# One pool of seven PSUM banks, masks of four chunks on TensorE, and new places for the last chunk's side work

## The edit

All banks but bank 3 become one pool, out of which pieces, scores, projections, values' projections, transposes and half outputs take the bank that was used longest ago in the plan (a piece of 512 keys still needs two neighbours, unless it is taken by halves). `plan()` itself now records the bank of each item (`HOME`), and each item waits for whoever read its bank last, by one semaphore for each kind of reader. In the last chunk banks 4, 5 and 7 are kept for the side work. The masks of chunks 0, 1, 2 and 5 are added by TensorE. The places of the last chunk's side work and the constants of `plan()` are new.

```diff
-BANKS = 3
...
-LIFT_LEAD, K_LEAD, Q_LEAD = 11289, 23774, 30458
+LIFT_LEAD, K_LEAD, Q_LEAD = 14771, 23532, 24797
...
-LAST_AT = (0, -1, 0, 1, 1, 1, 2, 3, 3, 3, 4, 6, 8, 10, 11, 12, 15, 16, 14, 19, 19, 19, 19, 20, 21, 21, 22)
+LAST_AT = (0, -6, 0, 0, 1, 1, 2, 2, 2, 2, 4, 5, 3, 7, 9, 11, 13, 15, 15, 17, 18, 17, 19, 19, 21, 22, 22)
...
-EARLIER, LATER = {"waiting": 414, "urgent": 304, "piece": 166, "score": 18, "pv": 25}, 87
-WAKE_TIME, WAKE_MARGIN, LATER_FRONT, SPACING = 215, 100, -114, 5345
-MASKED = (0,)
-BEHIND, LEAD = 3929, 1474
-PIECE_BANKS = (4, 5, 6, 7)
-MORE_BANK = 6
+EARLIER, LATER = {"waiting": 423, "urgent": 641, "piece": 160, "score": 29, "pv": 25}, 2168
+WAKE_TIME, WAKE_MARGIN, LATER_FRONT, SPACING = 215, 100, 572, 363
+MASKED = (0, 1, 2, 5)
+BEHIND, LEAD = 610, 4655
+HEADS_BANK = 3
+BANKS = tuple(bank for bank in range(8) if bank != HEADS_BANK)
+TURN_BANK, SUM_BANKS = 4, (5, 7)
+TURN_BANKS = (TURN_BANK, 6)
...
-def choose(item, turn):
+def choose(item, banks, turn):
 
-    single = sorted(PIECE_BANKS, key=turn)
+    single = sorted(banks, key=turn)
     if banks_of(item) == 1:
         return single[:1]
     if by_half(item):
         return sorted(single[:2])
-    return list(min(zip(PIECE_BANKS, PIECE_BANKS[1:]), key=lambda banks: max(map(turn, banks))))
+    return list(min(((a, a + 1) for a in banks if a + 1 in banks), key=lambda pair: max(map(turn, pair))))
...
-    banks = {b: [0.0, b] for b in range(BANKS)}
-    piece_banks = {b: [0.0, b] for b in PIECE_BANKS}
-    turns = itertools.count(BANKS + 1)
+    banks = {b: (0.0, k) for k, b in enumerate(BANKS)}
+    home = {}
+    turns = itertools.count(len(BANKS))
...
+    def best(item=("one",)):
+        closing = s_next >= CHUNK_FIRST[-1]
+        return choose(item, [b for b in BANKS if not closing or b != TURN_BANK and b not in SUM_BANKS], banks.get)
 
     def bank_ready():
-        return banks[next_bank()][0]
+        return banks[best()[0]][0]
 
-    def take_bank(free=None):
-        b = next_bank()
-        banks[b] = [free, next(turns)]
-        return b
+    def take_bank(item, free, b):
+        home.setdefault(item, []).append(b)
+        banks[b] = (free, next(turns))
...
+READERS = ("exp", "front_dve", "front_act", "act", "dve")
+READ, AFTER, MADE, reads = {}, {}, {}, dict.fromkeys(READERS, 0)
...
         def wait_free(engine, item):
 
-            if item in HOME:
-                for mark in filter(None, AFTER[item]):
-                    engine.wait_ge(*read_by(mark))
-            else:
-                engine.wait_ge(*free_for(item))
+            for mark in filter(None, AFTER[item]):
+                engine.wait_ge(*read_by(mark))
```

More of the change, by code:

```diff
@@ L259, in dma @@
         return queue_free + 700
-    def next_bank():
-        return min(banks, key=lambda b: banks[b][1])
+    def best(item=("one",)):
+        closing = s_next >= CHUNK_FIRST[-1]
+        return choose(item, [b for b in BANKS if not closing or b != TURN_BANK and b not in SUM_BANKS], banks.get)
     def bank_ready():
-        return banks[next_bank()][0]
-    def take_bank(free=None):
-        b = next_bank()
-        banks[b] = [free, next(turns)]
-        return b
+        return banks[best()[0]][0]
+    def take_bank(item, free, b):
+        home.setdefault(item, []).append(b)
+        banks[b] = (free, next(turns))
     def needs(n, item):
@@ L277, in needs @@
         return first, ("lift", "k", kc, d) if g == 0 and kc < LIFTED else ("stack", oc, kc)
[L279 to L283, removed]
     def piece_cost(item):
@@ L330, in do_job @@
     def do_job(k):
-        ready = job_ready(k)
+        ready, own = job_ready(k), best()[0]
         item = jobs.pop(k)
@@ L357, in do_job @@
                     ask(n)
-        take_bank(at)
+        take_bank(item, at, own)
     def gives_chunks(oc, i):
@@ L392, in piece_ready @@
             return None
-        return max([done[a] for a in asks] + [piece_banks[oldest(queue[p_next][1])[0]][0]])
+        return max([done[a] for a in asks] + [banks[best(queue[p_next][1])[0]][0]])
     def do_piece():
@@ L400, in do_piece @@
         masks = item[4] == item[3] // 2 and n in MASKED
-        own = oldest(item)
+        own = best(item)
         half = PE_COLUMN * (item[-1] + 2 * P * masks)
-        at = [pe(ready, half), pe(piece_banks[own[-1]][0], half)]
+        at = [pe(ready, half), pe(banks[own[-1]][0], half)]
         if by_half(item):
@@ L408, in do_piece @@
         for k, b in enumerate(own):
-            take_piece_bank(b, free[min(k, len(free) - 1)] if len(own) > 1 else free[-1])
+            take_bank(item, free[min(k, len(free) - 1)] if len(own) > 1 else free[-1], b)
         flat.append(item)
@@ L428, in do_score @@
         credit += rate() * weight[s] * count / HG
+        own = best()[0]
         at = act_on(pe(score_ready(), max(PE_COLUMN * cols, LOAD_WEIGHTS * count)), cols)
-        take_bank(at)
+        take_bank(("scores", s, heads_done // count), at, own)
         flat.extend(("scores", s, heads_done + k) for k in range(count))
@@ L443, in fixed @@
             cost, columns = {"turn_pair": (220, 2 * P), "shift": (110, P), "sums": (430, 4 * HG * VW)}[item[0]]
-            take_bank(act_on(pe(bank_ready(), cost), columns))
+            b = best()[0]
+            take_bank(item, act_on(pe(banks[b][0], cost), columns), b)
         elif item[0] == "half_out":
-            b = oldest(item)[0]
-            take_piece_bank(b, on("dve", pe(piece_banks[b][0], 860), 690))
+            b = best()[0]
+            take_bank(item, on("dve", pe(banks[b][0], 860), 690), b)
         flat.append(item)
@@ L538, in plan @@
     flat += [item for _, item in waiting]
-    return flat + after, clock["pe"]
-ORDER, END = plan()
+    return flat + after, home, clock["pe"]
+ORDER, HOME, END = plan()
 START = ORDER.index(("scores", 0, 0))
@@ L550 @@
     if use != ("sums", len(SECTIONS) - 1))}
[L552 to L556, removed]
-EXPS = [BANK_USE["scores", s, HG // together(s) - 1] + 1 for s in range(NSTEP)]
-FRONT_KINDS = ("lift", "proj", "v", "shift")
-OTHER_KINDS = ("weights", "piece", "sums", "half_out", "turn_heads", "turn_deq")
@@ L563 @@
[L563 to L568, removed]
+EXPS = [BANK_USE["scores", s, HG // together(s) - 1] + 1 for s in range(NSTEP)]
+ON_BANKS = ("lift", "proj", "v", "shift", "weights", "piece", "sums", "half_out", "turn_pair", "turn_heads", "turn_deq")
@@ L571, in reader @@
+MAKERS = ("front", "other")
+LAST_SUMS = ("sums", len(SECTIONS) - 1)
 def reader(item):
+    if item in BANK_USE:
+        return "exp"
+    if item[0] in ("lift", "proj", "v", "shift"):
+        return "front_dve" if item[0] == "lift" else "front_act"
     late = item[0] in ("turn_heads", "turn_deq") and item[1] >= EARLY
     return "act" if late or item[0] in ("weights", "sums") else "dve"
-HOME, READ, AFTER, READS = {}, {}, {}, {"dve": 0, "act": 0}
-used = {bank: (k - len(PIECE_BANKS), None) for k, bank in enumerate(PIECE_BANKS)}
@@ L596 @@
-LAST_IN_MORE = [item for item in OTHERS if item[0] in ("piece", "half_out") and MORE_BANK in HOME[item]][-1]
-assert all(ORDER.index(("half_out", k)) < ORDER.index(("split", len(CHUNKS) - 1)) for k in range(QB // PAIR))
+READERS = ("exp", "front_dve", "front_act", "act", "dve")
+READ, AFTER, MADE, reads = {}, {}, {}, dict.fromkeys(READERS, 0)
+used, made_by, late_banks = dict.fromkeys(BANKS), {"front": 0, "other": 0}, itertools.cycle(TURN_BANKS)
+for item in ORDER:
+    use = ("scores", item[1], item[2] // together(item[1])) if item[0] == "scores" else item
+    if item[0] == "attn_x" and item[1] < PAIR:
+        AFTER[item] = [used[SUM_BANKS[item[1]]]]
+    if use in AFTER or item[0] not in (*ON_BANKS, "scores"):
+        continue
+    if use not in HOME:
+        early = use[0] == "weights" or use[0] in ("turn_heads", "turn_deq") and use[1] < EARLY
+        HOME[use] = [TURN_BANK if early else next(late_banks)]
+    own, who = HOME[use], reader(use)
+    halves = 2 if by_half(use) else 1
+    AFTER[use] = [used[bank] for bank in own]
+    if who == "exp":
+        READ[use] = [(who, BANK_USE[use] + 1)]
+    else:
+        READ[use] = [(who, reads[who] + half + 1) for half in range(halves)]
+        reads[who] += halves
+        maker = "front" if who.startswith("front") else "other"
+        made_by[maker] += halves if len(own) > 1 else 1
+        MADE[use] = maker, made_by[maker]
+    for half, bank in enumerate(own):
+        used[bank] = READ[use][half if len(own) > 1 and halves > 1 else -1]
@@ L617, in build @@
         psum = ctx.enter_context(nc.psum_tensor("psum", [P, 8, CH], F32))
-        o_ps = psum[:, BANKS, :]
+        o_ps = psum[:, HEADS_BANK, :]
         idle_ps = o_ps
@@ L684, in build @@
         queries_in = [sem(f"queries_in{n}") for n in range(len(CHUNKS))]
-        front_made, piece_made = sem("front_made"), sem("piece_made")
-        front_read = [sem(f"front_read{bank}") for bank in range(BANKS)]
-        bank_read = {who: sem(f"bank_read_{who}") for who in ("dve", "act")}
```

(25 more changed lines are left out.)

## The computation

```python
score = jnp.einsum('bhqd,bhkd->bhqk', Q, K) / jnp.sqrt(jnp.float32(d))
score = score - NEG * (1.0 - causal)
weights = jax.nn.softmax(score, axis=-1)
attn = jnp.einsum('bhqk,bhkd->bhqd', weights, V)
x = _layernorm(x + merge_heads(attn) @ ow)
...
xq, xs = _mx_quantize(x2)      # block maximum / 7.5 as scale, nearest FP6 value
wq, ws = _mx_quantize(w2)
out = (xq * xs[..., None]).reshape(x2.shape) @ (wq * ws[..., None]).reshape(w2.shape).T + bias
x = _layernorm(x + out)
```

## Baseline

| | before |
|---|---|
| time, median of 3 (range) | 332.0 us (331.68 to 333.57) |
| the profiled execution, its own time | 332.72 us |
| its span on the slowest core (core 5); all cores | 330.9 us; 326.2 to 330.9 us |
| TensorE busy | 315.9 us (95%) |
| VectorE busy | 247.1 us (75%) |
| ScalarE busy | 188.6 us (57%) |
| GpSimd busy | 95.1 us (29%) |
| chain that ended last: PE, DVE, POOL | 78%, 13%, 3% |
| granted TensorE clock, core 5 | 0.983 |
| TensorE, values waiting for GpSimd's cut | 2.2 us in 5 waits |
| weight loads of scores waiting for an exponential, 48 to 265 us | 20.3 us in 41 waits |
| weight loads of pieces waiting for a maximum, 48 to 265 us | 15.7 us in 35 waits |

### Its profile

The page is one execution under the profiler, slowest core; times in us unless marked ns, Lnnn a source line. Parts: engine busy times, 40 slices in busy tenths (PEclk is TensorE's granted clock), DMA queues, the critical chain, the costliest instruction groups (busy, mean ns, idle before and its releaser), DMA issues.

```text
span 330.9 us, 5622 instructions; the slowest of 8 cores (326.2 to 330.9 us)
## 1 busy us (share of the span) xinstructions
PE 315.9 (95%) x1982; PEld 190.5 (58%) x1982; DVE 247.1 (75%) x491; ACT 188.6 (57%) x384; POOL 95.1 (29%) x126
## 2 busy tenths in 40 slices
PE   6899999999999999999999999999999899999693
PEld 2367766556656455666555566665555566666462
DVE  6605589999887887798678878876888859646764
ACT  1442332664667776585787668666856458557213
POOL 9830322434242001425100142400003334214332
PEclk9999999999999999999999999999999899999689
DMA  6993265827709100020870000000000000000001
GB/s 93 303 236 99 111 110 118 126 81 105 117 8 129 17 4 0 2 48 4 135 200 2 0 2 1 3 2 2 0 0 3 2 2 0 2 35 32 3 0 63
DMA packets 12700, 18.19 MB, mean 55 GB/s; under 512 B 1792, under 2 KB 6400, under 8 KB 12672
## 3 DMA queue, kind: packets, MB, share of 16 engines
q1 hardware_dynamic: 12672, 17.83, 26.1%
HBM read 8.65 MB, written 3.15 MB: 36 GB/s over the span
## 4 chain that ended last, share of the span: by engine, by line
PE 78%; DVE 13%; POOL 3%; DMA 2%; issue 1%; ACT 1%; SPq 0%; POOLq 0%; DVEq 0%
PE psum L1016 20%; PE psum L1046 20%; PE psum L1067 18%; PE psum L955 6%; PE psum L968 4%; DVE tops L1359 3%; DVE psum L1354 2%; DMA xqT<-in_xq_t 2%; PE psum L981 2%; POOL probs L1495 2%; PE psum L1114 2%; PE psum L1077 1%; PE psum L1144 1%; PE psum L1103 1%; PE psum L1120 1%
## 5 line engine op out<-in xcount | busy, mean ns | idle before, releaser
L1224 ACT ACTIVATE probs<-psum 128x512 f32<-128x512 f32 (+4 forms) x302 | 151.4, 558 | 65.7 <-PE psum L1046 62.5
L1359 DVE TENSOR_REDUCE tops<-psum 128x2 f32<-128x1024 f32 (+1 forms) x104 | 120.8, 1200 | 37.8 <-PE psum L1016 27.1
L1046 PE MATMUL psum<-q_st,k_st 128*128 128x512 f32 (+7 forms) x432 | 109.9, 346 | 0.0
L1016 PE MATMUL psum<-k_st,q_st 126*128 126x512 f32 (+1 forms) x320 | 101.0, 400 | 1.4 <-DVE tops L1359 0.7
L1046 PEld LDWEIGHTS psum<-q_st,k_st 128*128 128x128 f32 x432 | 70.7, 191 | 44.5 <-ACT probs L1224 24.8
L1495 POOL TENSOR_TENSOR probs<-probs,cut 128x256 uint32<-128x256 uint32 x64 | 48.3, 765 | 112.5 <-ACT probs L1224 110.0
L1067 PE MATMUL psum<-probs,v_st 128*17 128x512 f32 (+7 forms) x864 | 74.8, 439 | 2.4 <-POOL probs L1495 2.2
L1354 DVE CUSTOM_DVE_ANT_0 psum<-psum,edge 128x256 f32<-128x256 f32 (+1 forms) x112 | 59.2, 586 | 13.8 <-PE psum L1016 13.7
L1016 PEld LDWEIGHTS psum<-k_st,q_st 126*128 126x128 f32 x320 | 54.2, 189 | 26.2 <-DVE tops L1359 11.8
L1067 PEld LDWEIGHTS psum<-probs,v_st 128*17 128x17 f32 x864 | 17.0, 96 | 28.8 <-ACT probs L1224 12.6
L1474 POOL TENSOR_TENSOR parts_k<-w_fT,parts_k 128x512 fp32r<-128x512 f32 x8 | 10.2, 1277 | 30.9 <-ACT w_fT L1172 30.9
(11 more groups left out here) (86 smaller groups left out, 219.9 us busy)
## 6 DMA issues: line engine op xcount, KB each, us to landing
k_st<-parts_k SPq DMA_DIRECT2D x21, 256.0 KB, 5.8
q_st<-q_parts SPq DMA_DIRECT2D x42, 64.0 KB, 2.6
xT<-in_x_t SPq DMA_DIRECT2D x4, 512.0 KB, 9.1
q_parts<-parts_q SPq DMA_DIRECT2D x4, 512.0 KB, 4.5
xqT<-in_xq_t SPq DMA_DIRECT2D x2, 512.0 KB, 10.2
x_res<-in_x_own SPq DMA_DIRECT2D x1, 1024.0 KB, 9.2
out<-x_res SPq DMA_DIRECT2D x3, 256.0 KB, 2.2
k_st<-parts_k SPq DMA_DIRECT2D x6, 64.0 KB, 2.1
```

What stands on the lines that cost most here:

```text
L1016: last = nc.tensor.matmul(part_of(item, half, keys), q_st[:TOP_ROW, n % QBUFS, p, half, at:at + P], k[:TOP_ROW, pair, kc * CH:kc * CH + ke ...
L1046: last = nc.tensor.matmul(slot(use)[:, 0, at * cols:(at + 1) * cols], k[:, pair, kb * P:(kb + 1) * P], q_st[:, n % QBUFS, p, half, columns ...
L1224: nc.scalar.activation(probs[:, s % PROBS, h + 1 - n:h + 1, columns(s)], slot(use)[:, 0, :n * cols].rearrange("p (h q) -> p h q", h=n), AC ...
L1359: nc.vector.tensor_reduce(top, both_of(item, keys), AX_X, ALU.max).then_inc(freed(item)[0], 1)
```

## On the chip

New time over old: 0.9896, so faster.

| | before | after |
|---|---|---|
| time, median (range without one disturbed execution) | 332.51 us (331.68 to 333.57) | 329.24 us (328.50 to 330.25) |
| ratio after / before, 95% interval | | 0.9896 [0.9853, 0.9939] |
| the profiled execution, its own time | 332.72 us | 328.88 us |
| its span on the slowest core; all cores | 330.9 us; 326.2 to 330.9 | 327.1 us; 325.0 to 327.1 |
| granted TensorE clock, lowest to highest core | 0.983 to 1.000 | 0.995 to 1.000 |

The kernel became about 1% faster, 3.3 us between the medians. The lines that answer to the rows of before, all of the kernel after. First the windows of its slowest core, core 1, against the earlier trace rows: window, us, busy us of each engine (instructions), granted clock, DMA.

What follows compares the result with a forecast made beforehand. TensorE was taken to bound the middle, not always at its own pace, since its matmuls wait for banks. From 332 us, minus 9 (masks and pool), minus 1 (last chunk), plus 5.6 (mask matmuls): about 327.5 us, range 321.5 to 333.

Steps and rivals of the forecast that it cites:

- The middle of the kernel: 48 to 265 us: TensorE matmuls wait for banks held by maxima or exponentials; VectorE's maxima hold 15 of 217 us.
- Three more chunks' masks cost TensorE 5.6 us: Chunks 1, 2 and 5: 48 mask matmuls of 256 columns, some 0.12 us each, add 5.6 us on TensorE.
- VectorE gets rid of 12 us: 24 pairs swap masked passes for one plain maximum, about 0.5 us each; 8 pairs in chunks 1 and 2, VectorE full.
- Short waits for banks go, 8 to 10 us by pool and masks together: Seven shared banks let bursts run further ahead; with the masks, 8 to 10 of 15 us on the chain regained.
- The last chunk gives 1 us: In the last chunk, values wait for GpSimd behind side work; about 1 us was to be regained.
- the tail stays as it is: Behind the last values, a chain of small steps, about 15 us, was to stay.
- The strongest way to the other side: Masks pure cost where TensorE limits, scores queue behind slow maxima: 2 or 3 us regained, near 335 us; slower given 0.12.

## Afterwards

### Why the prediction came out near, and what it had missed

The main cause of the measured outcome (332.5 to 329.2 us, ratio 0.990 [0.985, 0.994]) is the new order of work at the seam between the last two chunks and behind it. It lets the last chunk's first scores run ahead of the last values and sums of the chunk before, so that TensorE no longer idles 1.60 us in 2.3 us there and no longer falls to 1.2 GHz behind it. With that seam alone put back into the changed kernel it took 332.4 us, ratio to before 1.000 [0.997, 1.004]; this version waits 0.58 us longer at the seam than the kernel before did, so that it overstates the seam by about that much. The new seam alone in the kernel before was not tried. The middle of the kernel, where the forecast saw the gain, became 1.4 us longer.

- *The forecast was 327.5 us, 4.5 us less than before.* Measured were 3.3 us less: the right direction, the size somewhat too high. That it came out so near is in good part luck. The forecast had 3.4 us less from the middle and 1 us less from the last chunk; counted on cores at the full clock the middle took 1.4 us more and the rest 2.2 us less, and the granted clock, which was in no term, gave the remainder. Two misses nearly cancelled.
- *Three more chunks' masks cost TensorE 5.6 us.* Right as a price: with the masks alone put on TensorE in the kernel before it took 337.3 us, 5.4 more than the 331.9 beside it.
- *VectorE gets rid of 12 us, above all where it is full, and this is part of what is regained.* This step failed as a cause. Put into the kernel before, the masks gave nothing back; taken out of the changed kernel they make it 1.3 us faster (327.9 us). In the kernel before, VectorE's masked passes were not what held TensorE up: a busy share of 92% beside a TensorE of 98% was taken for a limit, and so was the share of the maxima on the chain of waits. In the changed kernel the masks cost about 1 us of their 5.6, which suggests that the order, made with them, uses what they free; it doesn't mean that they pay.
- *Short waits for banks go, 8 to 10 us by pool and masks together.* This is the mis-sized term. VectorE's maxima did fall from 15 to 7 us on the chain of waits between 48 and 265 us, but in time much less came back: at the values of 256 queries just ahead of the last chunk, where both kernels have done the same work, the changed one is 1.4 us later (232.4 us behind the first piece, not 231.0). With some 5.5 us paid for the masks that is about 4 us regained, not 9. That the pool carries it is right only together with the order: with the banks split again the changed kernel took 343.6 us, and the pool alone in the order of before 350.9 us (in both the banks were given out by a simpler rule, whose share wasn't tried).
- *The last chunk gives 1 us, where values wait behind side work, and the tail stays as it is.* The wait was seen, and what follows on it was not. From the values of 256 queries just ahead of the last chunk to the last matmul a core of before at the full clock took 65.3 us, the changed kernel 63.1: 2.2 us, not 1. The seam is 0.8 to 1.3 us of it, the rest lies in the new places behind it, which no run took apart. The tail did stay, 14.7 us from the last values to the end of the last matmul on full-clock cores of both kernels; but on six of the eight cores of before it took 16.1 to 16.9 us, part of it at half clock. The clock was the term that the sum lacked. Filling TensorE's waits in the kernel before with ten matmuls that do nothing gave 1.3 us (0.4 to 2.2) by the clock alone.
- *The strongest way to the other side was 335 us, the masks pure cost and scores queueing behind slow maxima.* Both halves exist, in other kernels than this one: the first in the kernel before with masks (337.3 us), the second in the kernel before with the pool (350.9 us, of which 15.1 us are weight loads of scores waiting for maxima between 48 and 265 us).

How much of it is clock can be counted in three ways. By time, ten idle matmuls in the kernel before gave 1.3 of 3.3 us. By the cores' median spans over all executions, 328.4 us for all cores of before, 327.1 for its 112 cores with a mean clock of 0.998 or more and 326.0 after, it is 1.3 of 2.4 us, and the 1.1 us that remain are shorter waits. By the one traced execution of each, first piece to the last matmul and the mean of eight cores, it is 2.1 of 2.9 us (298.4 before, 296.3 at the full clock, 295.5 after), in an execution of before that had lost its clock on more cores than most. So the clock is about half, and whether it is more than half is not settled. Nor is it settled where the 0.9 us between 2.4 and 3.3 come from; they are inside the intervals.

On the clock the Trainium skill, *TensorE: Matmul & The Clock Gate*, Part 1 (the HAM clock gate), says that the throttled state is the default and that activity releases it, and that it varies from run to run how many matmuls run in it at a kernel's start. The traces here agree with the first: a half-clock stretch stood behind the idle time, and filling it with idle matmuls took that stretch away. The second is about a kernel's start, which nothing here measures; in the middle of this kernel chance shows too, since of eight cores with the same 1.60 us of idle time five fell and three did not.

### What to carry to other kernels

When one engine runs at its limit through the middle of a kernel, look for the gain where it pauses, and price a pause on TensorE by what the granted clock does behind it as well as by its length: compare a core that kept its clock with one that lost it, counted from the same first piece of work to a place where both have done the same. Before relieving a second engine at the first one's expense, take the relief alone and see whether anything comes back; 92% busy isn't a limit if nobody waits for it. And a buffer pool and the order that was worked out for it are one change: tried apart, each looked 14 to 19 us bad. A total that comes out near its forecast is checked stretch by stretch before its reasons are believed.

### What the runs showed of the hardware

- Cores of one execution with the same program and the same idle time differed in granted clock: three of before's eight kept 1.00 behind the seam, and the loss on the others was 1.1 to 1.3 us in the last chunk. Behind the last values two kept it, and the loss on the others was 1.3 to 2.2 us up to the last matmul.
- A float32 matmul of 128 columns, identity by identity, shows as two instructions of 0.12 us each, 0.24 us in all, where a transpose of 128 columns shows as one of 0.12 us.
- Four score matmuls of 256 columns took 0.71 to 0.75 us at the full clock and up to 1.20 us in the stretch where the clock fell.
- Cores at the full clock repeat each other closely: from the first piece to the last matmul the eight cores of the kernel after lie within 0.15 us of each other, while their spans differ by 2.1 us.
